# Image 15 routed ahead of image 14's ranking, left-over tokens ranked before the last image, and the last images' results loaded on computed counts

## Chip, core and metric

One core of one Trainium2 chip. The metric is device time in microseconds (us) of one execution of the whole program, from the inputs in HBM to the output in HBM; of the kernel before there are three runs and one profiled execution.

## What is computed

`x` is 16 images of 128 channels and 28x28 pixels, f32. A depthwise-pointwise convolution block is added to each image, then the pixels are taken as 12544 tokens of 128 values, and a mixture of 16 experts, of which each token takes its best two, is added to them:

```
x = x + conv(_ln_c(x))                 # 3x3 depthwise, batch norm, relu, prune; 1x1, batch norm, relu, prune
t = tokens(x)                          # 16 images x 784 pixels, 128 values each
logits = _ln_t(t) @ wg                 # 16 experts
top 2 of 16, their softmax as weights
t = t + sum_e weight_e * ((silu(y @ w0[e]) * (y @ w1[e])) @ wo[e]),   y = _ln_t(t)
x = back to NCHW
```

## The kernel before

The five engines have programs of their own that meet at semaphores; the order on each engine is the order in which its block in `block_kernel` is written.

**First stage: images.** `over_images` runs `step(s, ...)` for s = 0 to 19 on every engine. In one step the images are at different places of a pipeline: image s is centred and normed, image s-1 convolved (`conv` on PE, the remaining taps in `conv_tap` on DVE), image s-2 pruned and added (`norm1`, `prune1`, `pointwise`, `norm2`, `prune2`; the result is `x1`), and its tokens are projected on the experts (`tokens` on PE, `token_squares` on ACT, `token_rstd` and `choose` on DVE); for "round" s-3 the tokens find their places (`one_hot`, `place` and `find_slots` on DVE, `positions` on PE), ACT fills the rows (`token_rows`, `token_rows2`), and POOL sends them to HBM, 128 rows to an indirect DMA (`send`, L485), sorted by expert, into `sent`. An image gives 6 tiles of 128 tokens, so 12 sends; the 16 pixels that are left of each image make one more round, the "rest", of 2 tiles and 4 sends. It is round 16, after image 15. The slots of a round depend on the counts of all rounds before it (`used`).

**Drain and table.** Steps 16 to 19 have no new image. Then PE counts tokens by expert (L1158 to L1166), and DVE and PE make the table of work (L908 to L967): which expert and which rows each of 16 "halves" (128 tokens) and 98 "pairs" (256 tokens) has. Pairs are in the order in which the rounds complete them. While the table is brought to the engines PE runs 24 matmuls whose results nobody reads (L1181).

**Second stage: halves and pairs.** `over_steps` runs 16 halves and 98 pairs. SP loads the sorted rows (L381) into one of 8 slots; PE transposes (L1225), multiplies with the expert's weights (L1231 for halves, L1238 for pairs), and with `wo` (L1246); ACT scales the result (L640); POOL scatters it to its token's place in `result`, 128 rows to an indirect DMA (L500), 16 for the halves and 196 for the pairs. A slot is loaded anew when the scatters of the work before it in that slot have landed (`y_out`): pair n waits for pair n-8, and pair n of the first eight for halves 2n and 2n+1. DVE splits weights and activations into high and low parts (L1012, L1015) and multiplies the hidden values (L1020).

**Results back to images.** `fetch(b)` on SP loads both results of image b's tokens (L390), DVE adds the two (`sum_results`, L982), PE transposes them, DVE adds them to the image in `xres` (L988 and L993), and `store` writes it out (L395). For images 0 to 11 this lies within the pairs, at steps given by a bound that holds for all inputs: `needs(b)` pairs,

```
def needs(b):
    return (TPI * TOP * P * (b + 1) + EXPERTS * (PAIR - 1)) // PAIR
```

Image 12 is fetched when 93 pairs have been scattered; the rest (`yre`, L415) and images 13, 14 and 15 when all 98 have; images 13, 14 and 15 are stored after the rest has been added to them.

## Time and profile before

| | |
|---|---|
| runs of the kernel before | 611.9, 612.15, 613.49 us; median 612.15 |
| profiled execution, its own time | 612.09 us |
| its span, first to last instruction | 610.4 us |
| busy: PE, DVE, ACT, POOL | 544.4, 449.9, 366.6, 417.4 us |
| mean granted TensorE clock | 0.947 of full speed |

The span is read in three stretches: the first stage to about 250 us, the drain and the table to about 297 us, halves and pairs to about 583 us, with the last results and stores to 610.4 us. A busy share is a mean over all of them; what a change in one is worth is read from that one. POOL's entries are DMAs that it issues: the time shown is POOL's own, and the transfer lands later.

### The profile page before, as it was taken

The page shows a single profiled execution, that of the slowest core. Times are in us where ns is not written, and L with a number is a line of the kernel's source. Part 1 is how long each engine was busy: PE and PEld are TensorE (multiplying, and loading weights), DVE is VectorE, ACT ScalarE, POOL GpSimd, SP SyncE. Part 2 cuts the span into 40 slices and gives each one's busy share as a digit, 9 for nine tenths or more (in the row PEclk, how much of TensorE's full clock was granted, in tenths as well). Part 3 has the DMA queues.
Part 4 walks back from the last instruction along what each step waited for, and adds up shares of the span by engine and source line. Part 5 has one row for each costly group of instructions (what it writes and reads, how often), then busy time and mean ns, then how long its engine had stood idle before and what let it go on. Part 6 is the DMA issues. An engine that isn't in the chain of part 4 may idle for free.

```text
span 610.4 us, 12372 instructions
## 1 busy us (share of the span) xinstructions
PE 544.4 (89%) x3813; PEld 459.5 (75%) x3813; DVE 449.9 (74%) x1348; ACT 366.6 (60%) x1020; POOL 417.4 (68%) x433
## 2 busy tenths in 40 slices
PE   7999999999999998432999999999999999999923
PEld 6666666666666666321799999999999999999912
DVE  3569999999999999957456666677677767777724
ACT  2246666566666665532267777776777777777710
POOL 4005777777777777777775677777777777777750
PEclk8999999999999999875799999999999999999975
DMA  8879411111111111115632333555555555455438
GB/s 166 195 201 350 150 53 54 53 52 52 52 52 52 52 52 49 52 49 106 139 93 80 98 103 101 159 179 162 163 179 177 163 179 175 133 167 183 166 116 284
DMA packets 54419, 76.98 MB, mean 126 GB/s; under 512 B 13152, under 2 KB 38624, under 8 KB 54368
## 3 DMA queue, kind: packets, MB, share of 16 engines
q1 hardware_dynamic: 37616, 48.74, 28.3%
q0 software_dynamic: 13056, 26.97, 13.4%
q10 hardware_dynamic: 3696, 0.64, 0.9%
q8 instruction: 26, 0.43, 0.3%
q14 instruction: 25, 0.20, 0.1%
HBM read 39.75 MB, written 36.56 MB: 125 GB/s over the span
## 4 chain that ended last, share of the span: by engine, by line
PE 59%; DVE 17%; ACT 8%; issue 6%; DMA 6%; POOL 2%; DVEq 0%; SPq 0%; POOLq 0%; ACTq 0%
PE pair L1238 20%; PE pair L1246 12%; PE pair L1091 6%; PE pair L1115 5%; PE pair L1225 3%; DMA result<-hs,acc_x 3%; DVE acc_x L766 3%; ACT sq L558 3%; PE pair L1100 2%; PE pair L1079 2%; PE pair L1069 2%; PE pair L1231 2%; POOL result L500 2%; DVE pair L742 2%; ACT hs L547 1%
## 5 line engine op out<-in xcount | busy, mean ns | idle before, releaser
L500 POOL DMA_INDIRECT result<-hs,acc_x x212 | 217.2, 1024 | 69.4 <-issue 56.6
L485 POOL DMA_INDIRECT sent<-rows,slot x192 | 189.0, 984 | 88.0 <-issue 56.1
L1020 DVE TENSOR_TENSOR acc_x<-xpad,pair 128x512 f32<-128x512 f32 (+1 forms) x114 | 74.1, 650 | 86.3 <-ACT xpad L647 85.6
L1238 PE MATMUL pair<-xT_hi,wup_hi 128*128 128x256 f32 x392 | 118.8, 303 | 0.0
L1091 PE MATMUL pair<-xpad,tap_diag 128*128 128x392 f32 x320 | 111.9, 496 | 6.0 <-ACT hs L542 6.0
L1246 PE MATMUL pair<-wo_sb,acc_x 128*128 x848 | 113.0, 274 | 0.6 <-DVE acc_x L1020 0.6
L1238 PE MATMUL pair<-xT_hi,wup_lo 128*128 128x256 f32 x392 | 111.0, 283 | 0.0
L1238 PE MATMUL pair<-xT_lo,wup_hi 128*128 128x256 f32 x392 | 110.8, 283 | 0.0
L1246 PEld LDWEIGHTS pair<-wo_sb,acc_x 128*128 128x128 f32 x848 | 104.4, 191 | 1.0 <-issue 1.0
L1091 PEld LDWEIGHTS pair<-xpad,tap_diag 128*128 128x128 f32 x320 | 59.4, 189 | 55.2 <-DVE xpad L726 9.5
L647 ACT ACTIVATE xpad<-pair 128x512 f32<-128x512 f32 (+1 forms) x114 | 64.6, 567 | 57.4 <-PE pair L1238 51.6
L742 DVE SCALAR_TENSOR_TENSOR pair<-xpad,taps,pair 128x392 f32<-128x392 f32 x128 | 79.2, 629 | 10.2 <-PE pair L1091 7.9
L1238 PEld LDWEIGHTS pair<-xT_lo,wup_hi 128*128 128x128 f32 x392 | 75.1, 192 | 0.0
L1238 PEld LDWEIGHTS pair<-xT_hi,wup_hi 128*128 128x128 f32 x392 | 75.1, 191 | 0.0
L1238 PEld LDWEIGHTS pair<-xT_hi,wup_lo 128*128 128x128 f32 x392 | 74.8, 191 | 0.0
L1012 DVE TENSOR_TENSOR wup_lo<-w,wup_hi 128x512 fp32r<-128x512 f32 x98 | 68.0, 694 | 4.1 <-ACT wup_hi L627 3.7
L640 ACT ACTIVATE hs<-pair,acc_x 128x128 f32<-128x128 f32 x212 | 67.8, 371 | 1.7 <-PE pair L1246 1.7
L558 ACT ACTIVATE sq<-pair 128x128 f32<-128x128 f32 x98 | 25.6, 283 | 69.5 <-PE pair L1115 69.5
L627 ACT CAST wup_hi<-w 128x512 fp32r x98 | 60.1, 613 | 2.7 <-issue 2.0
L1225 PE MATMUL pair<-ident,acc_x 128*128 128x128 f32 x212 | 42.1, 274 | 2.4 <-DMA acc_x<-sent 1.6
L630 ACT CAST xT_hi<-pair 128x256 fp32r<-128x256 f32 x98 | 36.6, 374 | 8.9 <-PE pair L1225 7.8
L1015 DVE TENSOR_TENSOR xT_lo<-pair,xT_hi 128x256 fp32r<-128x256 f32 x98 | 40.9, 417 | 0.1
(210 smaller groups left out, 791.4 us busy)
## 6 DMA issues: line engine op xcount, KB each, us to landing
acc_x<-sent SPq DMA_DIRECT2D x98, 130.0 KB, 2.1
rows<-result SPq DMA_DIRECT2D x28, 384.0 KB
xres<-in_x SPq DMA_DIRECT2D x16, 392.0 KB, 3.8
out_x<-xres SPq DMA_DIRECT2D x13, 384.0 KB
w<-in_L_ffn_w SPq DMA_DIRECT2D x2, 2048.0 KB, 13.6
result<-hs,acc_x POOLq DMA_INDIRECT x212
sent<-rows,slot POOLq DMA_INDIRECT x192
sent<-padrow SPq DMA_DIRECT2D x1, 2080.0 KB, 14.3
```

Of the source, the lines that this page charges most:

```text
L485: g.indirect_dma_start(out=sent, out_offset=bass.IndirectOffsetOnAxis(ap=to[:, t, c:c + 1], axis=0), in_=from_[:, t, c, :], in_offset=None ...
L500: g.indirect_dma_start(out=result, out_offset=bass.IndirectOffsetOnAxis(ap=xd[:, u, h, P + 1:P + 2].bitcast(I32), axis=0), in_=yb[:, u, h, ...
L627: a.copy(wup_hi[:, s % 2, :], w01[:, bass.ds(expert, 1), :, :].rearrange("p o a m -> p (o a m)")).then_inc(whi_done, 1)
L640: ins = a.activation(yb[:, u, h, :], yP[t % 2][:, h - where.start, :], ACT.Copy, scale=xd[:, u, h, P:P + 1])
L647: a.activation(hidden(sg[:, t % 2, :], width), hidden(upP[t % 2][:, 0, :], width), ACT.Silu).then_inc(silu_done, 1)
L742: ins = v.scalar_tensor_tensor(sums, xpad[:, p, r0:r0 + HALF_ROWS, t % 3:t % 3 + WIDTH], taps[:, t:t + 1], sums, ALU.mult, ALU.add)
L1012: v.tensor_tensor(wup_lo[:, s % 2, :], w01[:, bass.ds(expert, 1), :, :] .rearrange("p o a m -> p (o a m)"), wup_hi[:, s % 2, :].bitcast(F3 ...
L1020: v.tensor_tensor(hidden(hh[:, t % 2, :], width), hidden(sg[:, t % 2, :], width), hidden(upP[t % 2][:, 1, :], width), ALU.mult).then_inc(h ...
L1091: ins = t_.matmul(convP[:, h, :].rearrange("p (r c) -> p r c", c=WIDTH), tap_diag[:, k, :], xpad[:, p, r0:r0 + HALF_ROWS, k % 3:k % 3 + WI ...
L1225: ins = t_.transpose(xTP[:, h - where.start, :], xd[:, u, h, 0:P], ident[:, :])
L1238: ins = t_.matmul(upP[k][:, c // 2, c % 2 * PAIR:(c % 2 + 1) * PAIR], wp[:, k, chunk], xp[:, k, :, :].rearrange("p h n -> p (h n)"), start ...
L1246: ins = t_.matmul(yP[k][:, h, :], hh[:, k, c * PAIR + h * P:c * PAIR + (h + 1) * P], wo_sb[:, bass.ds(expert, 1), c, :].rearrange("p o d - ...
```

## The change

**In the drain** step 16 is the last common step; what followed is written out by hand. On DVE the first pruning of image 15 (`prune1`) stands ahead of image 14's `choose`; image 15's second pruning stands ahead of image 14's `place`. PE gets 16 and 12 matmuls that nobody reads (`keep_warm`). The rest becomes round 15 and image 15 round 16, so that the rest's tokens are projected, chosen and placed first, in a PSUM bank and in columns of their own (`is_rest`, `columns`, `image_of`). Image 15's slots are computed while PE makes the table's sums, the rest's after the table. `set_places` moves from step 17 to step 0. POOL sends image 14, image 15, then the rest, as before.

**At the end** DVE computes, for images 12, 13 and 14 (with the rest), how many pairs the table really has up to them (`begun`, `late_f`, `late_i`, `late_at`), and SP waits for the scatters of so many instead of the bound (`wait_for_results`). Images 14 and 15 are fetched and added in halves (`fetch_half`, `sum_half`), the last image is also added and stored in halves (`add_last`), the rest is fetched ahead of image 14, and ACT stores images 12, 13 and 14. The tile `x32` moves into the place of `xpad`.

```diff
@@ SP @@
-            for n in range(PAIRS - SLOTS, needs(EARLY)):
-                sp.wait_ge(y_out[n % SLOTS], results_out(n))
-            fetch(EARLY, yin_early)
-            for n in range(needs(EARLY), PAIRS):
-                sp.wait_ge(y_out[n % SLOTS], results_out(n))
+            wait_for_results(0)
+            fetch(EARLY)
+            wait_for_results(1)
+            fetch(EARLY + 1)
+            wait_for_results(2)
+            sp.wait_ge(xT_done, PAIRS)
             for t in range(RTILES):
                 sp.dma_start(yre[:, :, t, :], r_main[MAIN + t * P:MAIN + (t + 1) * P, :, :]).then_inc(rest_in, 16)
-            for b in range(EARLY + 1, BATCH):
-                fetch(b, yin_early if b == EARLY + 1 else yin_late)
+            fetch_half(BATCH - 2, 0)
+            fetch_half(BATCH - 2, 1)
             for b in range(EARLY):
                 if fetched_at(b) + 9 >= PAIRS + LAG:
                     store(b, TPI * P)
-            store(EARLY, TPI * P)
-            sp.wait_ge(rest_added, 1)
-            for b in range(EARLY + 1, BATCH):
-                store(b, PIXELS)
+            for n in range(PAIRS - SLOTS, PAIRS):
+                sp.wait_ge(y_out[n % SLOTS], results_out(n))
+            fetch_half(BATCH - 1, 0)
+            fetch_half(BATCH - 1, 1)
+            for h, columns_of in enumerate((slice(0, HALF_COLUMNS), slice(HALF_COLUMNS, PIXELS))):
+                sp.wait_ge(o_done, BATCH + h)
+                sp.dma_start(ov[:, BATCH - 1, columns_of], xres[:, BATCH - 1, columns_of]).then_inc(stored, 16)
...
@@ POOL @@
+            send(BATCH - 2, 0, TPI)
+            send(LAST_ROUND, 1, TPI, slots_found=BATCH)
+            send(REST_ROUND, 0, RTILES, slots_found=BATCH + 1)
...
@@ ACT @@
+            norm1(BATCH - 1, 1)
+            keep_x1(BATCH - 2, 0)
+            gate_exp(BATCH - 2, 0, TPI)
+            norm2(BATCH - 1, 1)
+            act.wait_ge(x1_kept, BATCH - 1)
+            a.copy(left[:, 0:BATCH - 1, :], xres[:, 0:BATCH - 1, TPI * P:]).then_inc(left_done, 1)
+            token_rows(BATCH - 2, 0, TPI, False)
+            token_rows2(BATCH - 2, 0, TPI)
+            token_squares(*rest)
+            token_squares(*last)
+            gate_exp(*rest)
+            keep_x1(BATCH - 1, 1)
+            token_rows(*rest, False)
+            token_rows2(*rest)
+            gate_exp(*last)
+            token_rows(*last, False)
+            token_rows2(*last)
...
-            act.dma_start(out.rearrange("b c h w -> c b (h w)")[:, 0:EARLY + 1, TPI * P:], xres[:, 0:EARLY + 1, TPI * P:]
-                          ).then_inc(rest_stored, 16)
+            act.dma_start(ov[:, 0:EARLY, TPI * P:], xres[:, 0:EARLY, TPI * P:]).then_inc(rest_stored, 16)
+            for b in range(EARLY, BATCH - 1):
+                act.wait_ge(o_done, b + 1)
+                act.dma_start(ov[:, b, :], xres[:, b, :]).then_inc(stored, 16)
@@ DVE @@
+                if not loop and s == BATCH:
+                    prune1(BATCH - 1, 1, False)
                 if tokens_at:
                     choose(*tokens_at)
...
+            one_hot(*before_last, 0)
+            one_hot(*before_last, 1)
+            for k in range(3):
+                prune2(BATCH - 1, 1, k)
+            dve.wait_ge(x1_done, BATCH)
+            v.tensor_copy(left[:, BATCH - 1, :], x1[:, 1, TPI * P:]).then_inc(left_done, 1)
...
+            place(*before_last)
+            slots_of(*before_last)
+            for of in (rest, last):
+                token_rstd(*of)
+                choose(*of)
+                one_hot(*of, 0)
+                one_hot(*of, 1)
+                place(*of)
...
+            slots_of(*last)
             dve.wait_ge(tbl_pe, 1)
...
+            v.tensor_scalar(begun[:, :], pair[2][0:1, 0, 2:2 + LATE], halves_used[0:1, :], 0.5, ALU.subtract, ALU.mult
+                            ).then_inc(late_step, 1)
...
-            fill_rows(BATCH, 0, RTILES, False)
-            for k in range(3):
-                find_slots(BATCH, 0, RTILES, k)
+            slots_of(*rest)
+
+            dve.wait_ge(late_step, 1)
+            v.tensor_tensor(late_f[:, :, :], begun[:, :].unsqueeze(2).to_broadcast([1, LATE, SLOTS]),
+                            seven[:, :].unsqueeze(1).to_broadcast([1, LATE, SLOTS]), ALU.add).then_inc(late_step, 1)
...
-            sum_results(EARLY, True)
+            sum_results(EARLY)
+            sum_results(EARLY + 1)
             add_late(EARLY)
             dve.wait_ge(rest_in, 16 * RTILES)
             v.tensor_tensor(yrs[:, :, :], yre[:, 0, :, :], yre[:, 1, :, :], ALU.add).then_inc(rest_sum, 1)
-            sum_results(EARLY + 1, True)
+            add_late(EARLY + 1)
             dve.wait_ge(rest_T_done, 1)
             ends = xres[:, :, TPI * P:]
             v.tensor_tensor(ends, rest_T.rearrange("p (b n) -> p b n", n=REST), ends, ALU.add).then_inc(rest_added, 1)
-            for b in range(EARLY + 2, BATCH):
-                sum_results(b, False)
-                add_late(b - 1)
-            add_late(BATCH - 1)
+            sum_half(BATCH - 2, 0)
+            sum_half(BATCH - 2, 1)
+            add_late(BATCH - 2)
+            sum_half(BATCH - 1, 0)
+            sum_half(BATCH - 1, 1)
+            add_last(0)
+            add_last(1)
@@ PE @@
+            keep_warm(16)
+            pointwise(BATCH - 1, 1, False)
+            positions(BATCH - 2, 0, TPI, False)
+            keep_warm(12)
+            tokens(REST_ROUND, 0, RTILES, False)
+            tokens(LAST_ROUND, 1, TPI, False)
+            positions(REST_ROUND, 0, RTILES, False)
+            positions(LAST_ROUND, 1, TPI, False)
```

The drain on DVE, from image 14's gate logits (`lg`) on; `idx` and `hot` are image 14's chosen experts, `mk<-hs` with `h1_done` and `pwm` are image 15's first pruning. Before:

```order
L775 TENSOR_TENSOR lg<-pair,ls 128x96 [waits choose_step]
L785 MAX top<-lg 128x8 [waits lg_done]
L785 MAX top<-lg 128x8 x5
L787 TENSOR_TENSOR gate<-top 128x6 [waits choose_step]
L789 MAX_INDEX idx<-top,lg 128x8 x6
L791 CAST idxf<-idx 128x12 [waits choose_step]
L797 TENSOR_TENSOR hot<-iota_e,idxf 128x192 [waits choose_step]
L802 TENSOR_TENSOR hotm<-hot 128x96 [waits choose_step]
L749 TENSOR_REDUCE mk<-hs 128x1 [waits h1_done]
L752 SCALAR_TENSOR_TENSOR pwm<-mk,pwT 128x128 [waits pw_done,mk_step]
```

and of the change:

```order
L849 TENSOR_TENSOR lg<-pair,ls 128x96 [waits choose_step]
L817 TENSOR_REDUCE mk<-hs 128x1 [waits h1_done]
L820 SCALAR_TENSOR_TENSOR pwm<-mk,pwT 128x128 [waits pw_done,mk_step]
L860 MAX top<-lg 128x8 [waits lg_done]
L860 MAX top<-lg 128x8 x5
L862 TENSOR_TENSOR gate<-top 128x6 [waits choose_step]
L864 MAX_INDEX idx<-top,lg 128x8 x6
L866 CAST idxf<-idx 128x12 [waits choose_step]
L873 TENSOR_TENSOR hot<-iota_e,idxf 128x192 [waits choose_step]
L878 TENSOR_TENSOR hotm<-hot 128x96 [waits choose_step]
L827 TENSOR_REDUCE mk<-hs 128x1 [waits h2_done]
```

The pruning of image 15, for which PE's pointwise product waits, has moved ahead of eight rows of image 14.

The end of SP's queue, from the last store of an early image on; `rows<-result` and `w<-result` are fetches of whole or half images. Before:

```order
L395 DMA out_x<-xres 128x768 [waits o_done]
L390 DMA rows<-result 128x768 [waits y_out4,ysum_done,y_out3,y_out2]
L390 DMA rows<-result 128x768
L415 DMA yre<-result 128x2x128 [waits y_out0,y_out7,y_out1,y_out6,y_out5]
L415 DMA yre<-result 128x2x128
L390 DMA rows<-result 128x768 [waits ysum_done]
L390 DMA rows<-result 128x768
L390 DMA w<-result 128x768 [waits ysum_done]
L390 DMA w<-result 128x768
L390 DMA w<-result 128x768 [waits ysum_done]
L390 DMA w<-result 128x768
L395 DMA out_x<-xres 128x768 [waits o_done] x2
```

and of the change, from image 13's fetch on:

```order
L412 DMA rows<-result 128x768 [waits y_out5,y_out4,y_out6,y_out3,y_out7,y_out2,ysum_done,y_out1,y_out0]
L412 DMA rows<-result 128x768
L435 TENSOR_LOAD late_at
L435 ISA x16
L454 DMA yre<-result 128x2x128 [waits y_out5,y_out4,y_out6,y_out3,y_out7,y_out2,xT_done,y_out1,y_out0]
L454 DMA yre<-result 128x2x128
L442 DMA w<-result 128x384 x4
L417 DMA out_x<-xres 128x768 [waits o_done]
L442 DMA w<-result 128x384 [waits y_out6,y_out7,y_out5,y_out0,y_out4,y_out1,y_out3,y_out2]
L442 DMA w<-result 128x384 x3
L466 DMA out_x<-xres 128x384 [waits o_done]
L466 DMA out_x<-xres 128x400 [waits o_done]
```

Behind the wait for all scatters there were the fetches of the rest and of three images; now there are four half fetches of one image.

## Rows read from the trace of the kernel before

**Rows 1.** The page: busy time of the engines, share of the span, instructions.
```profile
PE 544.4 (89%) x3813; PEld 459.5 (75%) x3813; DVE 449.9 (74%) x1348; ACT 366.6 (60%) x1020; POOL 417.4 (68%) x433
```
**Rows 2.** Windows: length, PE, PEld, DVE, ACT, POOL busy, granted clock, DMA share, GB/s.
```profile
259.30:262.40 3.10, 2.98 (x4) 1.18 (x4) 1.91 (x13) 0.00 (x1) 2.49 (x3) 0.50 0.17 55
...
600.00:610.40 10.40, 3.72 (x15) 2.51 (x14) 4.58 (x5) 0.00 (x0) 0.00 (x0) 0.50 0.91 277
```
**Rows 3.** POOL's timeline: image 14's first send, the first scatter.
```profile
268.07 0.97 POOL L485 DMA_INDIRECT sent<-rows,slot  x1 [0.30 <-issue]
...
303.99 1.15 POOL L500 DMA_INDIRECT result<-hs,acc_x  x1 [0.30 <-issue]
```
**Rows 4.** POOL's scatters grouped, window 304 to 330 (count, busy, mean ns, idle before).
```profile
L500 POOL DMA_INDIRECT result<-hs,acc_x x18 | 18.6, 1034 | 8.9 <-ACT hs L640 5.2 <-issue 3.7
```
**Rows 5.** POOL's timeline: the longest idle time after 330.
```profile
341.71 0.96 POOL L500 DMA_INDIRECT result<-hs,acc_x  x1 [1.64 <-issue]
```
**Rows 6.** POOL's scatters grouped, window 330 to 590.3.
```profile
L500 POOL DMA_INDIRECT result<-hs,acc_x x195 | 199.8, 1025 | 60.9 <-issue 53.2 <-ACT hs L640 7.6
```
**Rows 7.** The chain from the last scatter to the end: start, us, what.
```profile
589.32 2.25 DMA result<-hs,acc_x
...
599.42 4.38 DMA w<-result
...
603.83 0.97 DVE cen L982
...
604.84 1.56 PE pair L1202 x6
...
606.42 0.96 DVE xres L993
```
**Rows 8.** DVE's timeline in the drain.
```profile
254.92 0.26 DVE L775 TENSOR_TENSOR lg<-pair,ls 128x96 f32<-128x96 f32 x1
...
258.00 0.96 DVE L749 TENSOR_REDUCE mk<-hs 128x1 f32<-128x784 f32 x1
...
264.62 1.03 DVE L766 SCALAR_TENSOR_TENSOR acc_x<-hs,mk,xres 128x784 f32<-128x784 f32 x1
...
271.12 0.17 DVE L663 SCALAR_TENSOR_TENSOR ls<-ls 128x6 f32<-128x6 f32 x1 [4.05 <-ACT ls L564]
...
275.18 0.17 DVE L815 TENSOR_TENSOR used<-usedn,used 128x16 bf16<-128x16 f32 x1
...
276.68 0.17 DVE L845 CAST slot<-slotf 128x12 int32<-128x12 f32 x1
...
281.26 0.16 DVE L908 TENSOR_TENSOR padf<-pair,base_e 1x16 f32<-1x16 f32 x1 [0.43 <-PE pair L1166]
```
**Rows 9.** PE pieces of the chain: pointwise (images 14, 15), tokens of 15, unread matmuls.
```profile
230.74 1.44 PE pair L1100 x4
...
259.38 3.00 PE pair L1100 x4
...
265.72 3.04 PE pair L1115 x12
...
292.21 4.93 PE pair L1181 x24
```
**Rows 10.** SP's timeline at the end: start, us, what.
```profile
591.95 0.89 SPq L415 DMA_DIRECT2D yre<-result  x2
```
**Rows 11.** The page: DMA issues of the rest's results (KB each, us to landing).
```profile
yre<-result SPq DMA_DIRECT2D x2, 128.0 KB, 2.4
```
**Rows 12.** Timelines of POOL and DVE: two scatters and the DVE instruction beside each.
```profile
544.55 1.38 POOL L500 DMA_INDIRECT result<-hs,acc_x  x1 [0.31 <-ACT hs L640]
...
549.20 0.97 POOL L500 DMA_INDIRECT result<-hs,acc_x  x1 [0.31 <-issue]
...
544.41 0.69 DVE L1012 TENSOR_TENSOR wup_lo<-w,wup_hi 128x512 fp32r<-128x512 f32 x1
...
549.43 0.68 DVE L1012 TENSOR_TENSOR wup_lo<-w,wup_hi 128x512 fp32r<-128x512 f32 x1
```

More of the change, by code:

```diff
@@ L43 @@
 CELLS = (1 + BATCH) * EXPERTS
+REST_ROUND, LAST_ROUND = BATCH - 1, BATCH
+WIDE = TPI + RTILES
 ROW = P + 2
@@ L151, in block_kernel @@
         head = sb("head", [1, 2], I32)
+        begun = sb("begun", [1, LATE])
+        seven = sb("seven", [1, SLOTS])
+        late_f = sb("late_f", [1, LATE, SLOTS])
+        late_i = sb("late_i", [1, 2, LATE, SLOTS], I32)
+        late_at = sb("late_at", [1, LATE, SLOTS], I32)
         scratch = acc_x1[:, :, :].rearrange("p k n -> p (k n)")
@@ L267, in over_images @@
                 step(n * 2 + 1, 1, True)
-            for s in range(BATCH, BATCH + 4):
-                step(s, s % 2, False)
+            step(BATCH, 0, False)
         def image_at(s, p, d, loop):
@@ L275, in round_at @@
         def round_at(s, p, d, loop):
-            if not loop and not 0 <= s - d <= BATCH:
-                return None
-            return s - d, (p - d) % 2, RTILES if not loop and s - d == BATCH else TPI
+            return (s - d, (p - d) % 2, TPI) if loop or s - d >= 0 else None
         def over_steps(eng, step, load_group):
@@ L596, in step @@
                     keep_x1(*kept_at)
-                if not loop and s == BATCH + 2:
-                    act.wait_ge(x1_kept, BATCH)
-                    a.copy(left[:, :, :], xres[:, :, TPI * P:]).then_inc(x1_kept, 1)
                 if lead_at:
@@ L615, in _ @@
             over_images(act, step)
+            rest, last = (REST_ROUND, 0, RTILES), (LAST_ROUND, 1, TPI)
+            norm1(BATCH - 1, 1)
[15 more added lines that the diff above has]
+            token_rows2(*last)
             act.wait_ge(padat_done, 1)
@@ L783, in choose @@
                 dve.sem_inc(choosing, 1)
-                for t in range(n):
+                at = columns(r, n)
+                for t in range(at.start, at.stop):
                     ins = v.max(top8[:, t, :], lg[:, t, :])
                 link(ins)
-                v.tensor_tensor(gate[:, 0, 0:n], top8[:, 0:n, 1], top8[:, 0:n, 0], ALU.subtract).then_inc(gap_done, 1)
-                for t in range(n):
+                v.tensor_tensor(gate[:, 0, at], top8[:, at, 1], top8[:, at, 0], ALU.subtract).then_inc(gap_done, 1)
@@ L891, in step @@
                     set_up()
-                if not loop and s == BATCH + 1:
                     set_places()
@@ L1122, in positions @@
                     pe.wait_ge(used_done, r)
-                ins = t_.matmul(posP[:, 0:n, :], before[:, :], hotm[:, 0:n, :], start=True, stop=False)
+                first = columns(r, n).start
+                ins = t_.matmul(posP[:, 0:n, :], before[:, :], hotm[:, first:first + n, :], start=True, stop=False)
                 ins = t_.matmul(posP[:, 0:n, :], ones_bf[:, :], used_at(r).unsqueeze(1).to_broadcast([P, n, EXPERTS]),
@@ L1154, in _, with keep_warm @@
             over_images(pe, step)
+            def keep_warm(times):
+                for k in range(times):
+                    t_.matmul(pair[1][:, 0, 0:PAIR], before[:, :], before[:, :].unsqueeze(1).to_broadcast([P, 2, P]),
+                              start=True, stop=True)
+            keep_warm(16)
[6 more added lines that the diff above has]
+            positions(LAST_ROUND, 1, TPI, False)
             def counts_at(b, row):
@@ L1160, in _ @@
             pe.wait_ge(used_done, BATCH)
-            for b in range(BATCH - 1):
+            for b in range(BATCH - 2):
                 counts_at(b, b + 1)
+            counts_at(BATCH - 2, REST_ROUND + 1)
             t_.matmul(pair[0][:, 1, 2 * EXPERTS:3 * EXPERTS], ones_bf[:, :], used[:, HEAD_ROUNDS, :], start=True, stop=True)
```

237 lines of the change are left out of this document (157 added, 80 removed).

## The prediction

> **What bounds the kernel now.** I read the page, then POOL's timeline from the drain to the end, then windows, DVE's timeline and the chain of the drain, then the chain of the end. On the page PE looks like the bound, 89% of the span against POOL's 68% [rows 1]. The stretches say more. In the drain PE mostly waits, and where it works it often has the lower of its two clock levels: 0.50, which is 1.2 GHz, in the window of image 15's pointwise product [rows 2]. So PE's work can be brought forward there.
>
> POOL can not be brought forward so easily. It starts image 14's sends at 268.07 and the first scatter at 303.99 [rows 3]: 28 sends in 35.92 us, 1.28 each, against 0.97 of work and 0.30 of idle time that follows nothing ("issue") [rows 3]. It has no gap there; it pays for sends that were ready before. From 304 to 330 it makes 18 scatters with 8.9 us of idle time before them [rows 4]; 18 x 0.30 = 5.4 is the usual, so 3.5 us is waiting for ACT's results. After 330 it makes 195 scatters with 60.9 us idle [rows 6], of which 58.5 are 195 x 0.30 and 1.34 one pause that waits for nothing [rows 5]. What is left, 1.1 us, is rounding. So from 268 to 590 POOL waits for results for 3.5 us in all. The busy share of 68% leaves out the 0.30 between two DMAs. POOL's last scatter starts at 589.32 and ends at 590.28; it has landed 2.25 us after its start, at 591.57 [rows 7].
>
> Behind that the reader is to see a serial tail: fetches of the rest and of images 13, 14 and 15, the last of which SP issues at about 599 because it waits for DVE's sum of image 13; it lands at 603.80, then sum, transposes, add until 607.38, and a store until the span's end at 610.4 [rows 7]. From the last scatter's end to the span's end that is 20.1 us.
>
> **The drain.** *Image 15 up to x1.* Its first pruning starts at 258.00 before [rows 8]. Now it starts when image 14's logits are made, 254.92 + 0.26 = 255.2 [rows 8], 2.8 us earlier. The pointwise product behind it takes 3.00 us at the lower clock (259.38) or 1.44 at the full one (230.74, image 14) [rows 9]; the 16 unread matmuls may or may not keep it there. DVE's choice of image 14, 2.8 us (255.2 to 258.00), now runs beside it. x1 of 15, which started at 264.62 [rows 8], is then made 2.8 to 4.2 us earlier.
>
> *From x1 to the table.* Before, 265.65 to 281.26 is 15.6 us [rows 8]: image 15's round, then 281.26 - 275.35 = 5.9 us for the rest's round behind it. Now the rest goes ahead of image 15 and only its projection (a third of image 15's, which took 3.04 at a mixed clock and so up to 1.0 [rows 9]), its `gate_exp` and its `place` stay in series, some 2 us by an estimate from these rows. So 4 us go here; with the clock uncertain I take 3.2 to 5. Together the table begins 6.0 to 9.2 us earlier; I take 7.5.
>
> *Added work.* Image 15's slots stand ahead of the wait for PE's table sums: their like was 1.1 us, and the wait they fill is about as long. `begun` adds some 0.2. The four `late` instructions, some 0.2 us each like the small DVE rows, stand ahead of DVE's first weight copy, behind the 4.93 us of unread matmuls [rows 9] that PE has still to run: nothing. Should these be covered no longer, they cost 0.8. `set_places`, seven small instructions, fills a wait of DVE's in step 0 for PE; uncovered it would cost some 0.2 us each. `keep_warm` fills PE's waits.
>
> *What POOL makes of it.* POOL's sends do not move. Image 14's slots come some 3 us later than before, but POOL reaches them at 268.07 only. Image 15's slots, at 276.68 before [rows 8], come some 2 us later, and POOL needs them at 268.07 + 12 x 1.28 = 283.4. The rest's come 7 us earlier and are needed at 298.8. So the first scatter still starts at 303.99. The results come 7.5 us earlier, so the 3.5 us of waiting go, and no more: POOL can't scatter sooner than it can issue. The other 4 us become idle time of PE, whose loads wait for scatters (a slot's load waits for the pair eight before it). **First term: -3.5 us**; its ends are -3.5 less 1 and -3.5 less 1.34, if the pause of rows 5 goes too.
>
> *Two sums move in front of POOL's end.* Images 12 and 13 are added by DVE while POOL still scatters. The scatter at 544.55 started while DVE's L1012 ran (544.41 to 545.10) and took 1.38; the one at 549.20, begun 0.23 before an L1012, took 0.97 [rows 12]. So an addition in progress costs a scatter up to its own rest, here 0.41. Two such sums cost 0 to 1.9 (two of 0.97 [rows 7]); as most scatters escape, I take 0.4. The last scatter then ends at 590.28 - 3.5 + 0.4 = 587.2.
>
> **The end.** From the inputs, counted with the reference, images 12, 13 and 14 with the rest need 80, 89 and 96 pairs, all of them 97, with one empty pair behind. Before, image 12 waited for 93 and the others for 98. SP reaches these waits after it has loaded the last pair, which needs pair 89's scatters, 16 scatters or 20 us before POOL's end; so images 12 and 13 are fetched at once there. The rest and image 14 need pair 95, four scatters (5.1 us) before the end; six issues at 0.45 us [rows 10] are over when the last scatter lands. What stays behind it is image 15: landing 1.29, SP's first issue 0.38 later as before (591.57 to 591.95) [rows 7, 10], at 588.9. Its landing is bounded by the rest's, 2.4 us after the issue with little beside it [rows 11], and by image 15's before, an issue of 0.45 and 4.38 us with stores beside it [rows 7]. ACT now issues the strip of left-over pixels and images 12 and 13 at just this time, so I take the latter: 593.7. Then half a sum (0.48), three transposes (0.78), half an add (0.48), each half of rows 7, and the 3.0 us from the last add to the end: 598.4. That is 11.2 us behind POOL's end, where it was 20.1. **Second term: -8.9 us**, -11.3 with the shorter landing.
>
> **Sum.** 610.4 - 3.5 + 0.4 - 8.9 = 598.4. Around the span lie 612.09 - 610.4 = 1.7 us. That gives **600.1 us**, 12.0 below the profiled 612.09 and as much below the median of 612.15.
>
> **Rivals.**
> *PE sets the pace.* For it: PE's 89% [rows 1], and the drain's whole 7.5 us. Then POOL would have to make up 4 us in the pairs. Against it: 1.1 us of slack after 330 [rows 6]. It gives 600.1 - 4.0 = 596.1.
> *The end is bound by bytes.* From 583.2 on the rest (0.26 MB), image 14's and 15's results (0.79 each) and five stores with the strip (2.1) make 3.9 MB. At the 277 GB/s of 600 to 610.4 [rows 2] that is 14.1 us and ends at 597.3, just inside the chain above. With the stores on two queues and 64-byte pieces in the strip it may be slower; at 210 GB/s it is 18.6 us, 601.8, and 603.5 in time, or 605 with a store behind.
> *The computed waits bring nothing.* If SP comes to them late (its queue waits for the last early store), images 13 and 14 stay behind the end; half of the second term goes: 604.6.
> *Slower: scatters that meet L1012.* DVE runs one L1012 in every pair, POOL two scatters. How they stand to each other is set by POOL's backlog, and the change alters that. The scatters after 330 took 199.8 us where 195 x 0.97 = 189.2 is the least [rows 6], so meetings cost 10.6 us now, 0.11 a pair. If one scatter of every pair meets L1012 at 0.41, that is 40 us, and the time 629. The change is lost from 0.11 + 12.0/98 = 0.23 a pair on. Against it: a scatter that was held up starts later and by that slips out of the next L1012. The Trainium skill, SBUF — State Buffer, section "SBUF: two separate sides", describes the cause: a DMA issued from POOL needs a port that it shares with DVE to write its descriptors, and a DVE instruction of certain kinds holds the port until it ends. By that rule every meeting costs a wait; the trace agrees for the scatter that starts inside an L1012 (1.38) and shows none for the one that began before it (0.97).
>
> **Chances.** The forecast 0.62; PE's pace 0.12 (596); bytes at the end 0.12 (to 605); late waits 0.05 (604.6); meetings 0.06, most of them dearer than 605, 0.04 of it slower than before; no change 0.03. The forecast's own spread is 1.5 us each for POOL's end and the tail, some 597.5 to 603. The range 596 to 605 takes in all but the last two and half of PE's. A measurement of this kernel can tell about 0.3%, 1.8 us, from no change: faster 0.93, the same 0.03, slower 0.04.
>
> **What would show it.** In the changed profile: the first scatter still at 304, with idle time of 0.30 before nearly every scatter after it (first term); the first half's transposes some 7 us earlier than at 297, and waits of PE for loads in the pairs that were not there before; the last scatter at 587; SP fetching images 12 and 13 near 570 and only four half fetches behind the last scatter; 11 us from there to the end. It is wrong if POOL's first scatter moves, if the scatters after 304 take much more than 1.29 us each, or if the fetch of image 15 lands later than 5 us after its issue.

## The result, and the profile after

| | kernel before | changed kernel |
|---|---|---|
| median | 612.54 us (4 runs, 611.9 to 613.49) | 605.32 us (4 runs, 603.93 to 606.66) |
| profiled execution, its span | 612.09, 610.4 | 604.33, 602.6 |
| last scatter's end to the span's end | 20.1 us | 15.6 us |

The ratio is 0.9887, with a 95% interval of 0.9865 to 0.9908: faster, as forecast, but by 7.2 us where 12.0 were forecast. The median lies 0.3 us above the range's upper end of 605.0.

The page of the changed kernel, busy time of the engines, stands to [rows 1]:

```profile
PE 542.7 (90%) x3842; PEld 457.5 (76%) x3842; DVE 451.5 (75%) x1357; ACT 366.8 (61%) x1020; POOL 421.0 (70%) x434
```

The shares have hardly moved; what changed is in stretches. The drain first: PE's row of image 15's pointwise product and the window that it fills (columns as in [rows 2]), then DVE's timeline, to be read beside [rows 8].

```profile
255.13 1.58 PE L1229 MATMUL pair<-hs,pwm 128*128 128x392 f32 x4 [2.79 <-DVE pwm L820]
...
255.13:256.71 1.58, 1.58 (x4) 0.67 (x4) 1.51 (x20) 0.21 (x1) 1.27 (x2) 1.00 0.24 79
```

```profile
253.48 0.26 DVE L849 TENSOR_TENSOR lg<-pair,ls 128x96 f32<-128x96 f32 x1
...
258.98 1.03 DVE L834 SCALAR_TENSOR_TENSOR acc_x<-hs,mk,xres 128x784 f32<-128x784 f32 x1
...
270.31 0.16 DVE L1011 TENSOR_TENSOR padf<-pair,base_e 1x16 f32<-1x16 f32 x1 [0.46 <-PE pair L1311]
```

This execution runs 1.44 us ahead already at image 14's logits (254.92 before, 253.48 now), so distances are compared. From the logits to image 15's `x1` it was 9.70 us and is 5.50; from there to the table's first instruction 16.64 and 11.33. The table begins 9.5 us earlier behind the same point. Image 15's pointwise product, which took 3.00 us at a granted clock of 0.50 [rows 2, 9], takes 1.58 at 1.00, the upper of the two levels (2.4 GHz).

Now POOL: its timeline with the first send, the first scatter and the last one (as [rows 3, 7]), and its scatters grouped in the windows 304 to 330 and 330 to 590.3 (as [rows 4, 6]):

```profile
49.17 1.14 POOL L529 DMA_INDIRECT sent<-rows,slot  x1 [28.23 <-DVE slot L925]
...
303.14 0.97 POOL L547 DMA_INDIRECT result<-hs,acc_x  x1 [0.30 <-ACT hs L705]
...
586.01 0.97 POOL L547 DMA_INDIRECT result<-hs,acc_x  x1 [0.30 <-issue]
```

```profile
L547 POOL DMA_INDIRECT result<-hs,acc_x x21 | 20.7, 984 | 6.4 <-issue 5.5 <-ACT hs L705 0.9
...
L547 POOL DMA_INDIRECT result<-hs,acc_x x191 | 198.9, 1041 | 58.2 <-issue 53.6 <-ACT hs L705 4.6
```

The first scatter hardly moved (0.85 us) although PE's first pair starts 10 us earlier (296.98 before, 286.60 now). From the first send on, 196 sends and 212 scatters follow one another, with never more than 0.32 us between two. In the kernel before there are five longer waits in this row, together 4.7 us beyond the usual 0.30, all between 321 and 342: the four that make the 3.5 us of [rows 4], and the pause of [rows 5]. Even the 0.85 us come from elsewhere: the first send starts 1.93 us earlier than before (51.10), where no edit of the drain or the end reaches, and from it to the first scatter 253.97 us pass instead of 252.89. The idle time left is the 0.30 us before every scatter: 21 x 0.30 = 6.3 of 6.4 and 191 x 0.30 = 57.3 of 58.2. The 3.5 us of waiting in [rows 4] and the pause of [rows 5] are gone. But the mean scatter after 330 takes 1041 ns instead of 1025.

The end, first the chain of waits from the last scatter on (as [rows 7]), then the timelines of SP and ACT, then two windows:

```profile
586.01 6.28 DMA result<-hs,acc_x
...
592.31 0.03 SPq L461
...
593.79 4.29 DMA w<-result
...
598.10 0.57 DVE cen L1108
...
598.72 0.92 PE pair L1346 x3
...
599.65 0.56 DVE xres L1119
```

```profile
582.89 0.89 SPq L454 DMA_DIRECT2D yre<-result  x2
583.82 1.90 SPq L442 DMA_DIRECT2D w<-result  x4
585.76 0.44 SPq L417 DMA_DIRECT2D out_x<-xres  x1
592.38 1.89 SPq L442 DMA_DIRECT2D w<-result  x4
...
587.71 0.43 ACTq L720 DMA_DIRECT2D out_x<-xres  x1
588.18 4.53 ACTq L723 DMA_DIRECT2D out_x<-xres  x3
```

```profile
586.00:589.00 3.00, 1.41 (x5) 0.79 (x5) 2.19 (x4) 0.00 (x0) 0.97 (x1) 0.50 0.92 283
589.00:592.40 3.40, 1.09 (x4) 0.50 (x3) 1.52 (x2) 0.00 (x0) 0.00 (x0) 0.50 1.12 307
```

The last scatter starts at 586.01 and ends at 586.98, but is in HBM only 6.28 us after its start; before it was 2.25 [rows 7]. All that time SP holds image 15's fetch back, since it waits for this landing. The windows show what the DMA engines do meanwhile: they are full (share 0.92 and 1.12; a transfer counts in the window in which it starts, so that a share can pass 1). SP has issued the rest's results, image 14's four half fetches and, at 585.76, the store of image 11; ACT issues its strip and three stores from 587.71 on.

### The profile page after: what moved, and what is told of

It is laid out like the page before. It is cut to its first block, busy times and chain, and to the rows that moved or that the text cites. A ratio compares the mean times of both kernels' runs of the same rounds, so it can differ in the third digit from the quotient of the medians.

```text
span 602.6 us, 12509 instructions
## 1 busy us (share of the span) xinstructions
PE 542.7 (90%) x3842; PEld 457.5 (76%) x3842; DVE 451.5 (75%) x1357; ACT 366.8 (61%) x1020; POOL 421.0 (70%) x434
## 4 chain that ended last, share of the span: by engine, by line
PE 46%; POOL 13%; DVE 12%; issue 11%; DMA 9%; ACT 7%; SPq 1%; DVEq 0%; POOLq 0%; ACTq 0%
PE pair L1388 15%; PE pair L1396 10%; POOL result L547 7%; POOL sent L529 6%; PE pair L1220 6%; DMA result<-hs,acc_x 4%; PE pair L1244 3%; DMA acc_x<-sent 3%; PE pair L1375 3%; PE pair L1198 2%; DVE acc_x L834 2%; ACT sq L607 2%; PE pair L1229 2%; PE pair L1208 2%; PE pair L1381 2%
## 5 line engine op out<-in xcount | busy, mean ns | idle before, releaser
L547 POOL DMA_INDIRECT result<-hs,acc_x x212 | 219.5, 1036 | 64.6 <-issue 59.1
L695 ACT CAST xT_hi<-pair 128x256 fp32r<-128x256 f32 x98 | 36.5, 372 | 15.8 <-PE pair L1375 14.4
```

The source lines that it names most:

```text
L547: g.indirect_dma_start(out=result, out_offset=bass.IndirectOffsetOnAxis(ap=xd[:, u, h, P + 1:P + 2].bitcast(I32), axis=0), in_=yb[:, u, h, ...
```

## Experiments

Three lengths describe every run: from the first scatter's start to the last one's end (POOL's stretch), from the last scatter's start until it has landed (the chain's piece `DMA result<-hs,acc_x`), and from the last scatter's end to the span's end (the tail). The tail holds all of the landing but its first 0.97 us.

The first scatter's start is no part of the three: it lies between 300.97 and 306.65 us in the 17 profiles of changed kernels. In each of them the sends run without a gap from POOL's first send to the first scatter, which comes 251.8 to 254.9 us later. The first send goes with the granted clock from 5 to 49 us: it starts at 49.1 to 49.2 in the four profiles with 0.96 (the changed kernel's first one among them), at 50.0 to 51.5 in the eight with 0.92 (as in the kernel before, 51.10), and at 51.7 to 52.1 in the five with 0.88. None of the edits that tell these kernels apart lies there. By chance or not, in the last eight rows of the table the first scatter starts at 305.4 in the mean, in the other nine of changed kernels at 302.9, and that hides part of what those eight gain at the end.

Medians are to be compared with the kernel before as measured beside them.

| run | POOL's stretch | landing | tail | median, us | before, beside it |
|---|---|---|---|---|---|
| kernel before | 286.3 | 2.25 | 20.1 | 612.54 | |
| changed kernel | 283.8 | 6.28 | 15.6 | 605.32 | 612.54 |
| r_after_again | 284.3 | 5.45 | 15.8 | 605.08 | 612.11 |
| s_after | 283.7 | 5.93 | 15.3 | 605.04 | 613.2 |
| e1_drain_alone | 283.0 | 2.24 | 20.0 | 609.17 | 612.91 |
| s_drain_alone | 281.8 | 2.24 | 20.0 | 610.0 | 613.2 |
| e2_pairs_later | 285.7 | 5.47 | 15.0 | 604.37 | 612.91 |
| e11_no_keep_warm | 282.6 | 5.33 | 14.9 | 604.07 | 612.11 |
| e3_stores_behind | 282.5 | 5.22 | 16.9 | 605.41 | 612.91 |
| e4_no_stores | 282.9 | 3.37 | 11.9 | 601.54 | 612.91 |
| e5_store11_early | 283.3 | 4.36 | 15.2 | 604.66 | 611.03 |
| e6_act_with_sp | 281.5 | 4.48 | 16.2 | 603.44 | 611.03 |
| e7_half_by_act | 283.8 | 3.68 | 12.9 | 603.46 | 611.03 |
| e8_act_after_half | 283.1 | 3.31 | 12.9 | 603.82 | 611.03 |
| e9_image12_ahead | 284.7 | 5.62 | 14.0 | 604.17 | 612.11 |
| e10_images12_13_ahead | 281.8 | 6.58 | 14.9 | 603.72 | 612.11 |
| s_half_by_act | 281.9 | 3.75 | 12.8 | 602.81 | 613.2 |
| s_act_after_half | 283.9 | 3.47 | 13.1 | 603.61 | 613.2 |

**The drain alone** (`e1_drain_alone`). The end of the kernel before is put back on SP, ACT, DVE and PE:

```diff
-            wait_for_results(0)
-            fetch(EARLY)
...
+            for n in range(PAIRS - SLOTS, needs(EARLY)):
+                sp.wait_ge(y_out[n % SLOTS], results_out(n))
+            fetch(EARLY, yin_early)
+            for n in range(needs(EARLY), PAIRS):
+                sp.wait_ge(y_out[n % SLOTS], results_out(n))
```

> The new drain with the end of the kernel before: images 13 to 15 and the left-over tokens are fetched behind the last pair again. Theory (POOL's 28 sends and 212 scatters set the pace, so a drain that is 10 us shorter is worth only the waiting for results behind the first scatters): last scatter ends at 586.9 to 587.3 as in the changed kernel, the end behind it takes the 20.1 us of before, the time is 608.5 to 609.5. Rival 1 (PE sets the pace): 602 to 605. Rival 2 (the first term is worth nothing and the whole gain comes from the end): 612.0 to 612.8.

Ratio 0.9941 (0.9918 to 0.9964), 3.7 us below the kernel before, as the theory had it; 3.2 us in the repetition. The table is ready as early as in the changed kernel (first pair at 286.88), so PE had its 10 us there too. The chain of this run, at the last scatter:

```profile
584.17 2.24 DMA result<-hs,acc_x
586.42 0.02 issue
586.43 0.03 SPq L435
```

Where no fetch or store is issued in the 9 us ahead of it, the last scatter lands in 2.24 us. The landing became longer only with the new end.

**Is PE's start worth anything?** `e2_pairs_later` doubles the unread matmuls ahead of the pairs (the first piece), `e11_no_keep_warm` drops those in the drain (the other two).

```diff
-            for k in range(WARM):
+            for k in range(2 * WARM):
...
-            keep_warm(16)
...
-            keep_warm(12)
```

> The changed kernel with 48 unread matmuls ahead of the pairs where it has 24 (4.43 us in its trace), so that PE's first pair starts some 4.4 us later. Theory (POOL sets the pace; the results stand ready 4 to 12 us ahead of their scatters): first scatter still at 303.1, time 605.0 to 606.3. Rival (PE's start counts): 609 to 610.

> The changed kernel without the 28 unread matmuls that PE makes in the drain while it waits. Theory (POOL's sends and scatters are the pace, the drain has 5 to 10 us to spare): PE's first pair 0 to 4 us later than at 286.6 with a granted clock below 0.72 in the drain, first scatter and time as the changed kernel's within 1 us. Rival (the drain's length counts): the time rises by what the first pair is late.

PE's timeline of `e2_pairs_later`, the unread matmuls and the first pair's work:

```profile
283.79 7.43 PE L1329 MATMUL pair<-before 128*128 128x256 bf16 x48
291.06 0.27 PE L1375 MATMUL pair<-ident,acc_x 128*128 128x128 f32 x1
```

The first pair starts at 291.06 and POOL's first scatter at 300.97: 9.9 us between them, where the changed kernel has 16.5 (286.60 to 303.14). The scatter did not stay at 303.1 as expected, as the first send was early (49.19) and the sends quick. The time is 604.37, no longer than the changed kernel's elsewhere. Without the 28 matmuls the granted clock from 259.5 to 268 is 0.59 instead of 0.99, and the first pair starts at 291.42. That is 12.7 us ahead of the first scatter, where the three profiles of the changed kernel have 14.0 to 16.5; the time is 604.07, and the changed kernel beside it has 605.08. So neither delay shows in the time; both rivals are out.

But the backlog on POOL is not endless. With the lead of 9.9 us POOL waits again, at the places of [rows 4] and [rows 5]:

```profile
322.72 0.97 POOL L547 DMA_INDIRECT result<-hs,acc_x  x1 [0.84 <-ACT hs L705]
...
335.76 0.97 POOL L547 DMA_INDIRECT result<-hs,acc_x  x1 [1.60 <-issue]
```

Beyond the usual 0.30 that is 1.8 us, and POOL's stretch is the longest of the changed kernels, 285.7. In the kernel before the lead was 7.0 us and the waits 4.7; lead and waits add up to 11.8 in both. With leads of 12.7 us (`e11_no_keep_warm`, `s_drain_alone`) and more there is no wait. By an estimate from these profiles a shorter drain is worth something up to a lead of some 12 us, and nothing beyond.

**What holds the last scatter.** `e3_stores_behind` holds ACT's strip and stores until image 15 is summed; `e4_no_stores` has neither them nor SP's store of image 11: it leaves out these lines, and with them the output of the left-over pixels of images 0 to 11 and of images 11 to 14. The edit of the first:

```diff
             act.wait_ge(rest_added, 1)
+            act.wait_ge(ysum_done, BATCH + 2)
```

> The changed kernel with ACT's strip of left-over pixels and its stores of images 12 to 14 held until the second half of image 15 is summed. Theory (the last scatter lands late because other transfers share the DMA engines with it, ACT's strip and stores among them): the last scatter lands 2.3 to 4.5 us after its start where it took 6.28, image 15's first fetch is issued at 588.8 to 591, its halves land by 595, and the 1.7 MB of stores then run behind, 6 us at the 283 to 307 GB/s of the last stretch: 602 to 606. Rival (the landing is late by something of POOL's own, not by ACT's transfers): landing 6.3, fetch at 592.4, and the stores behind it make 607 to 610.

> The changed kernel without the strip of left-over pixels of images 0 to 11 and without the stores of images 11 to 14 (these parts of the output are not written). Theory (traffic): the last scatter lands 1.3 to 3 us after its start, image 15's first fetch is issued at 587.7 to 589.5 and lands within 2.4 to 4.3 us, time 597 to 600.5, as the prediction's sum has it or lower. Rival (the landing is late by something of POOL's own): landing 6.3, fetch at 592.4, time 602.5 to 605.

The chains at the end, of `e3_stores_behind` and then of `e4_no_stores`:

```profile
585.76 5.22 DMA result<-hs,acc_x
...
592.38 3.49 DMA w<-result
```

```profile
584.69 3.37 DMA result<-hs,acc_x
...
589.46 3.58 DMA w<-result
```

Without these stores the landing is 3.37 us: it is no matter of POOL's own. But the guess on whose transfers it is was half wrong: with ACT's held it is still 5.22, above the 2.3 to 4.5 expected, against 5.33 to 6.28 in the five profiles with the changed kernel's end. SP's transfers make most of it: image 11's store 5.22 - 3.37 = 1.9 us, and by difference from the drain alone, with no edit of their own, the fetches of the rest and of image 14 3.37 - 2.24 = 1.1. ACT's transfers make 0.1 to 0.3: in the three profiles with the changed kernel's end in which SP issues image 14's fetch as far ahead of the last scatter as here, 1.8 us, the landing is 5.33 to 5.47. In the other two, 5.93 and 6.28, SP's issues stand 0.2 and 0.4 us earlier and ACT's up to 0.5; that goes with the longer landing, but was not tried. Image 15's fetch gains too: 3.5 us from its last issue where it took 4.29. In `e4_no_stores` the profiled 599.3 is inside what was expected, the median of 601.54 is 1 us above; its tail of 11.9 is what the prediction's sum gave (11.2) and 0.7 more. In `e3_stores_behind` the stores run behind the last addition, and the tail is longer, 16.9 us.

**Clearing the way.** `e5_store11_early` stores image 11 before SP waits for image 14. On top of that `e6_act_with_sp` holds ACT until the last scatter has landed, `e7_half_by_act` lets ACT also fetch image 15's second half first, and `e8_act_after_half` holds ACT until the first half of image 15 has landed (`act.wait_ge(y_late[2], 16 * TOP)`). The edit of the first, and what the third adds to it; the second has only its waits:

```diff
+            for b in range(EARLY):
+                if fetched_at(b) + 9 >= PAIRS + LAG:
+                    store(b, TPI * P)
             wait_for_results(2)
...
-            for b in range(EARLY):
-                if fetched_at(b) + 9 >= PAIRS + LAG:
-                    store(b, TPI * P)
...
-            fetch_half(BATCH - 1, 1)
...
+            for n in range(PAIRS - SLOTS, PAIRS):
+                act.wait_ge(y_out[n % SLOTS], results_out(n))
+            for k in range(TOP):
+                act.dma_start(yin_late[:, 1, k, TPI // 2:, :],
+                              result[k * TOKENS + (BATCH - 1) * (TPI * P):k * TOKENS + BATCH * (TPI * P), :]
+                              .rearrange("(p t) d -> p t d", p=P)[:, TPI // 2:, :]).then_inc(y_late[3], 16)
             act.wait_ge(rest_added, 1)
```

> The changed kernel with SP's store of image 11 (added at 579.5, but stored at 585.8, just ahead of the last scatter) moved ahead of SP's wait for image 14. Theory (each transfer that is under way in the last scatter's time lengthens its landing by its share; image 11's store by 1.9 us, the step from 5.22 with ACT's transfers held to 3.37 without image 11's store too): landing 3.6 to 4.5 us, from the last scatter's end to the span's end 13.0 to 14.2 us where the changed kernel takes 15.6, time 602.5 to 604. Rival (the end is bound by all its bytes, and what leaves is filled by ACT's stores): 15.0 to 15.6 us, time 604.5 to 605.5.

> As the kernel with image 11's store moved, and ACT's strip and stores of images 12 to 14 held until the last pair's results have landed, as SP's fetch of image 15 is. Theory: landing 2.5 to 3.6 us; the fetch then shares the engines with ACT's stores and takes 4.3 to 5.5; from the last scatter's end to the end 12.0 to 13.8 us, time 601 to 603.5. Rival (bytes at the end): ACT's 1.3 MB now begin 2 to 3 us later and the end with them, 14.5 to 16 us, time 604 to 606.

> As the last, and ACT issues the second half of image 15's fetch ahead of its strip and stores, beside SP's first half. Theory (the four issues of 0.47 us are in series on the path): the second half's last issue 0.9 us earlier and ahead of all stores; from the last scatter's end to the end 11.2 to 13.0 us, time 600.5 to 602.5. Rival (the landing of the fetch is set by bytes, not by its issue): as the kernel without this, within 0.5 us.

> As the kernel with image 11's store moved, and ACT's strip and stores of images 12 to 14 held until the first half of image 15 has landed. Theory: landing of the last scatter 2.5 to 3.6 us, of the fetch 3.5 as where the stores were held to the end; then 1.3 MB of stores and image 15's 0.4 MB, 5.9 us at 290 GB/s from about 592.5: from the last scatter's end to the end 12.5 to 14.0 us, time 601.5 to 604. Rival (something else holds the landing): 15 us.

The chains at the end: of `e5_store11_early`, `e6_act_with_sp` and `e8_act_after_half`.

```profile
588.23 4.36 DMA result<-hs,acc_x
...
594.42 5.41 DMA w<-result
```

```profile
584.34 4.48 DMA result<-hs,acc_x
...
590.21 6.81 DMA w<-result
```

```profile
588.77 3.31 DMA result<-hs,acc_x
...
593.47 3.37 DMA w<-result
```

`e5_store11_early` has the shorter landing that was expected (4.36), and yet a tail of 15.2 us: image 15's fetch now meets ACT's stores and takes 5.41 instead of 4.29. In `e6_act_with_sp` fetch and stores start together, the fetch takes 6.81, and the tail is 16.2, longer than even the rival had it. In both the theory's tail failed: the time goes to the same bytes at another place. Only where image 15's fetch stands ahead of the stores (3.7 us in `e7_half_by_act`, 3.4 in `e8_act_after_half`) does the tail come to 12.9. The medians of this group do not show it yet: 603.46 for `e7_half_by_act`, above the 602.5 expected at most, is 0.9887 (0.9849 to 0.9925) of the kernel before beside it, just the changed kernel's ratio in its own comparison.

The last scatter's landing differs by one more thing: in the two runs with 4.4 us SP issued image 14's fetch 1.2 us ahead of the last scatter's start, in the runs with 3.3 to 3.8 us 1.8 us ahead. No run varied this alone.

**Stores still earlier.** On top of `e7_half_by_act`, `e9_image12_ahead` lets ACT store image 12 as soon as it is added, and `e10_images12_13_ahead` image 13 too, added ahead of the wait for the rest:

```diff
+            for b in range(EARLY, EARLY + 1):
+                act.wait_ge(o_done, b + 1)
+                act.dma_start(ov[:, b, 0:TPI * P], xres[:, b, 0:TPI * P]).then_inc(stored, 16)
             for n in range(PAIRS - SLOTS, PAIRS):
                 act.wait_ge(y_out[n % SLOTS], results_out(n))
```

> As the kernel in which ACT fetches the second half of image 15, and image 12 (added at 583.2) is stored at once without its last 16 columns, which the strip takes along. Theory (the tail's end is now set by the stores behind the last addition, 3.2 us of them): 0.39 MB or 1.4 us at 283 GB/s leave the tail, for 0 to 0.5 us more in the last scatter's landing; tail 11.5 to 12.6 us where that kernel took 12.9, time 2.5 to 4 us below the changed kernel. Rival (the store delays the fetch of the rest and of image 14, and so the last scatter, by as much): 12.9 to 14 us.

> As the last, and image 13 too: its addition goes ahead of DVE's wait for the left-over tokens' results, and its store out at once. Theory: another 0.39 MB leaves the tail, but it runs beside the fetches of the rest and of image 14 and the last scatters: landing of the last scatter 4 to 5.5 us instead of 3.3 to 3.7, which eats what the tail's end gains; tail 11.8 to 13.2 us. Rival (only bytes behind the last scatter count): 10.2 to 11.2 us.

The theory fell: the tails are 14.0 us, the upper end of the rival for `e9_image12_ahead`, and 14.9, above both guesses. The stretch behind the last addition did shrink, from 3.2 to 2.4 us, but the landing grew by more. In the chain of `e10_images12_13_ahead` it is the longest of all:

```profile
587.40 6.58 DMA result<-hs,acc_x
```

The rest's results, which the changed kernel's DVE sums 3.1 us after their issue (582.89 to 586.03), are summed 5.5 us after it in `e9_image12_ahead` (586.72 to 592.25) and 7.0 in `e10_images12_13_ahead` (585.16 to 592.11). So stores put into these microseconds go with a delay of what the chain waits for. (Image 14's fetch was issued only 1.3 us ahead of the last scatter in both, which may have a part in it.)

**Side by side.** The changed kernel, the two versions with a tail of 12.9 us and the drain alone, measured together on one chip; ahead of them the changed kernel once more, beside the last two.

> The changed kernel once more, on the chip on which the next two run. Theory (POOL's pace plus a tail with image 14's fetch, image 11's store and ACT's transfers in the last scatter's way): 282 to 285 us from the first scatter to the end of the last, then 15.0 to 15.7 us to the span's end; 605 us give or take 1.5, the spread of the first scatter's start (300.97 to 306.65 in the profiles so far). Rival (the 15.6 us of one profile were an accident): tail under 14 us.

> The changed kernel, beside the next three on one chip: 604 to 606 us, tail behind the last scatter's end 15.0 to 15.9 us.

> Image 11's store ahead of the wait for image 14, ACT's transfers behind the last landing, the second half of image 15 fetched by ACT. Theory (the landing behind other transfers is what the tail lost): tail 12.7 to 13.2 us, median 2.0 to 3.2 us below the changed kernel's on this chip. Rival (what the landing gains is taken by the stores behind it): within 0.8 us of the changed kernel.

> Image 11's store ahead of the wait for image 14, ACT's transfers behind the landing of image 15's first half. Theory: tail 12.7 to 13.2 us, median 2.0 to 3.2 us below the changed kernel's. Rival: within 0.8 us of it.

> The new drain with the end of the kernel before: tail 20 us, 2.5 to 3.5 us below the kernel before and 4.2 to 4.8 above the changed kernel. Rival (the drain gives nothing): within 1 us of the kernel before.

605.04, 602.81, 603.61 and 610.0 us, with 613.2 for the kernel before. The ratio of `s_half_by_act` to it is 0.9831 (0.9806 to 0.9855), that of the changed kernel 0.987 (0.984 to 0.99): 2.2 us below the changed kernel, as the 2.5 us in the tail let expect; it has the lowest median of the five. `s_act_after_half` has 0.9829 (0.9799 to 0.9858), its median is only 1.4 us below, less than the 2.0 expected. These intervals overlap with the changed kernel's; it is the tails that tell them apart clearly, 12.8 to 13.1 in two profiles each against 15.3 to 15.8 in the three of the changed kernel.

The chain of `s_half_by_act`:

```profile
585.72 3.75 DMA result<-hs,acc_x
...
589.92 3.56 DMA w<-result
...
593.50 0.57 DVE cen L1113
...
595.70 0.56 DVE xres L1124
```

The last addition ends at 596.26 and the span at 599.5. Of the 3.2 us behind it image 15's own last store takes 2.4, as in `e4_no_stores`, where no other store runs; so other stores that still run cost 0.8. What is left to gain lies there and in the 3.75 us.

## Why the prediction fell short

- **POOL is the bound:** right, and from further back than the prediction read it: not from 268 but from POOL's first send at 49.17 on there is no gap. A later start of PE changed nothing in the time (`e2_pairs_later`, `e11_no_keep_warm`). PE's pace as a rival is out; PE's transposes now wait 9.4 us for loaded rows where it was 1.6, as forecast.
- **The drain:** 9.5 us earlier, taken as 7.5 with an end of 9.2. In this execution the clock was at its upper level, so image 15 gained 4.2, the upper end given for it, and the table's part was 5.3, just beyond its 5. That is luck in part: in nine of the 16 profiles with the unread matmuls the product ran at 0.50 to 0.59 and took 2.6 to 3.0 us, and over all 16 the way from the logits to the table is 16.8 to 18.3 us (before 26.3), 8.0 to 9.5 less. Most of it had no effect on the time, as the prediction said of everything beyond 3.5 us; by the waits that ended it was 4.7.
- **First term, -3.5 + 0.4:** right in mechanism, and in sum within 0.6 us by the drain alone (3.7 and 3.2 us). That the last scatter ended at 586.98, forecast 587.2, is luck: the first send was 1.93 us early, the sends took 1.08 longer, and POOL's stretch shrank by 2.5 us, to 283.8 (281.5 to 285.7 in all). In its parts the term was off. The pause of [rows 5], read as one that waits for nothing and left standing, went too; it is there only in the two profiles with a lead under 10 us. Against that the mean of all 212 scatters was 1036 ns instead of 1024, 2.5 us in all; it lies between 1024 and 1039 in the 17 profiles, so that no run shows it to be the change's doing (see the last point).
- **Computed waits:** images 12 and 13 are fetched from 573.24 on, the rest and image 14 before the last scatter starts. Right, and the rival that they bring nothing is out.
- **Second term, -8.9: this is the step that failed.** "landing 1.29, SP's first issue 0.38 later as before" took the last scatter's landing from a place where nothing else was under way. The change itself puts the fetches of the rest and of image 14, image 11's store and ACT's stores there. The prediction counted ACT's stores against image 15's fetch, but nothing against the landing ahead of it. From the last scatter's end the landing took 5.33 us, 4.0 more. SP's issue was 0.3 shorter; image 15's fetch 5.70 (592.38 to 598.08) instead of 4.83, 0.9 more, as its last issue comes 1.41 us behind the first and not 0.45 (5.70 is past the 5 us that the prediction named as a sign of being wrong); sum, transposes and addition 0.4 more (2.13 for 1.74); the end behind them 0.6 less. 4.0 - 0.3 + 0.9 + 0.4 - 0.6 = 4.4, and 11.2 + 4.4 = 15.6. The landing is the largest part, and `e4_no_stores` shows what made it: without the stores the tail is 11.9.
- **Bytes at the end:** this rival (to 605) came nearest to the 605.3, but as two mechanisms and not one: the bytes that lie in the chain's way lengthen its landings, and those that are pushed behind it end later than it. `e3_stores_behind` moved time from the one to the other and gained nothing.
- **Scatters that meet L1012:** the mechanism is there, its price hardly moved. In all 18 profiles 729 scatters start inside DVE's subtraction for `wup_lo` (L1012, both inputs in SBUF). 576 of them take more than 0.05 us longer than the 0.967 of a free one, namely by what is left of the subtraction less 0.11 to 0.13 us. Of the 1599 that start inside DVE's `xT_lo<-pair,xT_hi` or `acc_x<-xpad,pair`, which read one input from PSUM, none takes over 0.98. With the few that meet DVE's copies and sums, such delays are 12.0 us in the kernel before, 14.2 in the changed one and 12.0 to 15.3 in all, and that is what the mean moves by. It is far from the 0.23 us a pair from which the change would have been lost. The sign that the prediction set, much more than 1.29 us a scatter after 304, was below the kernel before already: (199.8 + 60.9) / 195 = 1.34 by [rows 6]; it is 1.35 now.

What each transfer added to the landing is read from differences between runs; in what order the DMA engines served them was not looked at. The Trainium skill, DMA: Bandwidth & Descriptors, section "Issuing engines are not separate DMA queues", says that transfers from SP, ACT and GpSimd run on the same 16 engines and interleave, and that spreading them saves only the time to issue. The runs agree: `e7_half_by_act`, in which a second engine issues half of the fetch, has no shorter tail than `e8_act_after_half`, 12.9 us each.

What stays open: why more scatters meet DVE in one execution than in another of kernels with the same second stage (POOL's stretch is 281.5 to 284.7 us where it has no waits), and why the granted clock of the first 49 us, and with it POOL's first send, differs between executions.

## What to carry to other kernels

A latency that is read where the DMA engines are idle does not hold after work has been moved beside it: ask which transfers the change itself puts into those microseconds, and count the landing with them. At a kernel's end issue what the last chain waits for first and hold the stores until its loads are ahead of them; but what is pushed behind the chain must be short enough to end with it. Before shortening an engine's work, see whether the engine behind it has a backlog, and how long it is: ten microseconds of drain were worth three to four.

## What was not expected of the hardware

A scatter of 128 rows, which alone lands in 2.24 us, took 3.3 to 3.8 us behind image 14's fetch, 5.2 with image 11's store as well, and 6.58 behind the stores of images 12 and 13. How far ahead the fetch was issued went with it: 3.3 to 3.8 us where that was 1.8 us, 4.4 where it was 1.2. POOL, whose busy share reads 70%, is in fact without a gap for 408 indirect DMAs, since 0.30 us that count as idle lie between any two. A scatter that starts while DVE subtracts two tiles of SBUF takes longer by nearly all that is left of the subtraction, 0.41 us in [rows 12]; beside the DVE instructions named above that read PSUM none was held. And the unread matmuls do not keep the granted clock up reliably: from 259.5 to 268 it is 0.59 without them and 0.68 to 1.00 with them. From image 14's logits to the table it takes 19.8 us without them and 16.8 to 18.3 with them, and the time gains nothing by it.
